# Written-out first tiles in windowed attention, a grouped norm and gate, an earlier first scatter

**Profile.** One profiled execution on the slowest core, in us unless ns is written; L12 is line 12 of the kernel. 1 busy time (PEld: TensorE's weight loads), 2 busy tenths in 40 slices (PEclk: granted clock), 3 DMA queues, 4 the chain that ended last, 5 costly groups with the idle time before them and its releaser, 6 DMA issues. The chain is left out here.

```text
span 2787.3 us, 77103 instructions
## 1 busy us (share of the span) xinstructions
PE 2293.2 (82%) x28724; PEld 1666.6 (60%) x28724; DVE 1887.3 (68%) x4634; ACT 1465.3 (53%) x4092; POOL 1193.3 (43%) x1220
## 2 busy tenths in 40 slices
PE   2999998999869999996899988999874472996175
PEld 1777685777656777775577766777673251655143
DVE  5777556788555555555778756878566862996882
ACT  2888635888336666665688834888532012332011
POOL 1777415777103333331677713777300182110056
PEclk9999999999989999998999999999995585997577
DMA  2111111111102222222111110111013032002012
GB/s 80 35 33 33 25 39 29 33 33 35 52 6 61 59 57 60 56 58 72 33 33 36 33 39 21 33 33 33 17 34 86 10 42 40 2 2 61 0 28 33
DMA packets 100123, 104.71 MB, mean 38 GB/s; under 512 B 19632, under 2 KB 78000, under 8 KB 98992
## 3 DMA queue, kind: packets, MB, share of 16 engines
q1 hardware_dynamic: 88496, 91.43, 12.7%
q0 software_dynamic: 11264, 8.40, 2.3%
HBM read 27.54 MB, written 12.58 MB: 14 GB/s over the span
## 5 line engine op out<-in xcount | busy, mean ns | idle before, releaser
L606 POOL TENSOR_TENSOR t<-t 128x256 f32<-128x256 f32 x256 | 180.6, 727 | 440.3 <-DVE t L517 440.3
L620 POOL TENSOR_TENSOR t<-qn,comb 128x512 f32<-128x512 f32 x256 | 321.8, 1279 | 0.0
L922 POOL TENSOR_TENSOR qk<-t 128x512 f32<-128x512 f32 x128 | 161.8, 1285 | 355.5 <-issue 294.9
L474 ACT ACTIVATE prob<-psS,negmax 128x128 f32<-128x128 f32 x1024 | 279.3, 392 | 0.1
L526 DVE COPY kRs<-psS 128x512 f32<-128x512 f32 x128 | 88.5, 692 | 212.9 <-PE psS L332 212.9
L873 DVE TENSOR_TENSOR t<-psF,comb 128x1024 f32<-128x1024 f32 x128 | 155.7, 1218 | 99.2 <-PE psF L703 95.0
L1793 POOL DMA_INDIRECT xg<-yd,idx x64 | 62.9, 983 | 331.7 <-DVE idx L1929 314.0
L517 DVE TENSOR_TENSOR t<-psF,comb 128x512 f32<-128x512 f32 x256 | 173.7, 679 | 19.7 <-PE psF L309 13.8
L606 POOL TENSOR_TENSOR qk<-t 128x256 f32<-128x256 f32 x256 | 183.3, 740 | 0.0
L481 ACT COPY probT<-psPO 128x512 f32<-128x512 f32 x256 | 148.9, 583 | 62.1 <-PE psPO L361 61.0
L534 DVE TENSOR_REDUCE ss<-sq 128x8 f32<-128x512 f32 x256 | 172.6, 674 | 9.8 <-ACT sq L434 9.8
(11 more groups left out here) (307 smaller groups left out, 6210.8 us busy)
## 6 DMA issues: line engine op xcount, KB each, us to landing
VA<-V SPq DMA_DIRECT2D x256, 130.0 KB, 2.4
VW<-V SPq DMA_DIRECT2D x256, 65.0 KB, 2.2
VW<-V SPq DMA_DIRECT2D x256, 32.5 KB, 1.9
comb<-in_rope_a SPq DMA_DIRECT2D x4, 1024.0 KB, 6.5
yd<-Z SPq DMA_DIRECT2D x2, 2048.0 KB, 9.2
WA<-in_wqkv SPq DMA_DIRECT2D x4, 768.0 KB, 4.2
E<-in_ew SPq DMA_DIRECT2D x2, 1024.0 KB, 7.2
acc<-X SPq DMA_DIRECT2D x1, 2048.0 KB, 15.6
```

Of the source, the lines that this page charges most:

```text
L474: last = nc.scalar.activation(prob[:, q, s, :], psS[:, q, s * P:(s + 1) * P], ACT.Exp, bias=negmax[:, q, s:s + 1])
L606: return nc.gpsimd.tensor_tensor(out[:, a, :, 32 * h:32 * h + 32], x[:, a, :, 32 * h:32 * h + 32], y[:, a, :, 32 - 32 * h:64 - 32 * h], AL ...
L620: last = nc.gpsimd.tensor_tensor(out[:, 1], qn[:, 1], comb[:, u % TPB, x, 1].unsqueeze(1) .to_broadcast([P, HG, HD]), ALU.mult)
L922: last = nc.gpsimd.tensor_tensor(qk2[:, u % 2, :, :, 32 * h:32 * h + 32], t1[:, :, :, 32 * h:32 * h + 32], t2[:, :, :, 32 - 32 * h:64 - 32 ...
```

**Timings so far.**

| what | value |
|---|---|
| time, median of 3 | 2793.79 us |
| profiled execution's own time / its span | 2789.08 us / 2787.3 us |
| mean granted TensorE clock | 0.912 |
| busy: TensorE / VectorE / ScalarE / GpSimd | 82% / 68% / 53% / 43% |
| first windowed layer: prep block, first to last start | 44.92 to 47.71 us |
| first windowed layer: first transpose of attention | 48.16 us |
| one gate round in steady state (L1608 to the next L1608) | 3.31 us (2563.21 to 2566.52) |
| granted clock, 2556 to 2601 us (second gate) | 0.50 |
| granted clock, 2656 to 2787 us (second mixture's experts) | 0.80 |
| first mixture: last of the loads issued / first gate transpose | 2096.31 / 2098.63 us |

**Computes.**

```python
x = x + 0.5 * ffn(layernorm(x), ...)      # two layers of windowed attention + gated MLP
x = x + attn(layernorm(x), ...)           # sliding attention
x = x + 0.5 * ffn(layernorm(x), ...)
x = x + 0.5 * moe(layernorm(x), ...)      # 8 experts
x = x + linear_attn(layernorm(x), ...)
x = x + 0.5 * moe(layernorm(x), ...)

# inside each windowed layer
q, k, v = split(shift_token(x) @ wqkv)    # 8 heads of 64
q, k = rotary_xpos(l2norm(q) * qs, l2norm(k) * ksc)
x = x + local_attention(q, k, v) @ wo     # window 64, looks one window back
h = layernorm(shift_token(x)) * lg + lb;  h = h @ w1 + b1 ...

# inside each moe
scores = (x_flat @ Wg.T).T                # 8 x 4096
top_vals, token_idx = top_k(scores, 512); token_w = softmax(top_vals)
y = experts(x_flat[token_idx]) * token_w[..., None]
out = zeros.at[token_idx].add(y)
```

**Modification.**

`windowed_prep` is gone. Its scaling of the tables runs on VectorE inside the attention block after the first copy; its bias products and folded weights run in the last two turns. The turns before 0 are written out on TensorE, ScalarE and VectorE with tile 0's keys ahead of its queries, and GpSimd takes tile 0's keys first. In the mixture, `layernorm`, the wait for loads and `gate` become one block `norm_gate` that works in four groups of 8 tiles; the power for 1/sqrt is on GpSimd; the gate weights are replicated 16 times into `wrep`, so that one 512-column product makes the spread scores, which are transposed back to get the narrow ones. In the experts, expert 0's scatter comes before the third gather, with its products and output rows moved up on TensorE and VectorE.

```diff
+                    def bias_mm():
+                        after(pe, "q_sq", NT - 1)
+                        after(pe, "q_cos", NT - 1)
+                        after(pe, "q_sin", NT - 1)
+                        for c in range(2 * HC):
+                            last = nc.tensor.matmul(psF[:, 0, c:c + 1], W1[:, c, :], lb[:], start=True, stop=True)
+                        last.then_inc(prep_mm, 1)
+
+                    h_turn(0)
+                    k_mm(0)
+                    q_mm(0)
+                    h_turn(1)
+                    v_mm(0)
+                    q_mm(1)
+                    k_mm(1)
+                    h_turn(2)
+                    v_mm(1)
+                    k_turn(0)
+                    q_turn(0)
+                    q_mm(2)
+                    for i in range(NT + 1):
                         if inside(i + 2):
                             k_mm(i + 2)
-                        if inside(i):
+                        if inside(i) and i > 0:
                             k_turn(i)
                         if inside(i + 3):
                             h_turn(i + 3)
                         if inside(i - 1):
                             values(i - 1)
+                        if i == NT:
+                            bias_mm()
                         if inside(i):
                             scores(i)
...
+                    h_copy(0)
+                    squares(0, 1, "k")
+                    log(0, 1, "k")
+                    rnorm(0, 1, "k")
+                    squares(0, 0, "q")
+                    h_copy(1)
+                    log(0, 0, "q")
+                    rnorm(0, 0, "q")
+                    for i in range(-1, NT + 1):
...
+                    tables = comb[:].rearrange("p t x a d -> p (t x) (a d)")
+                    h_copy(0)
+                    nc.vector.tensor_tensor(tables, tables, qkrow[:].rearrange("p a d -> p (a d)").unsqueeze(1)
+                                            .to_broadcast([P, 2 * TPB, 2 * HD]), ALU.mult).then_inc(prep, 1)
+                    sums(0, 1, "k")
+                    floor(0, 1, "k")
+                    k_norm(0)
+                    dve.wait_ge(prep, p0 + 1)
+                    rotary(0, 1, t2, "q_sin", "q_sum")
+                    dve.wait_ge(W["q_sq"], base["q_sq"] + 1)
+                    rotary(0, 0, t1, "q_cos", "q_done")
+                    h_copy(1)
+                    sums(0, 0, "q")
+                    floor(0, 0, "q")
+                    for i in range(-1, NT + 1):
+                        if i == 0:
+                            kT_copy(0)
                         if inside(i + 2):
                             rotary(i + 2, 1, t2, "q_sin", "q_sum")
-                        if inside(i):
+                        if inside(i) and i > 0:
                             kT_copy(i)
...
+                        if i == NT - 1:
+                            nc.vector.tensor_scalar(W1g[:], W1[:], lg[:], None, ALU.mult)
+                        if i == NT:
+                            dve.wait_ge(prep_mm, p0 + 1)
+                            nc.vector.tensor_tensor(b1f[:], b1c[:], psF[:, 0, 0:2 * HC], ALU.add)
...
-                    for u in range(NT):
+                    pool.wait_ge(prep, p0 + 1)
+                    k_rotary(0)
+                    k_sum(0)
+                    q_sum(0)
+                    q_scale(0)
+                    for u in range(1, NT):
                         q_sum(u)
                         k_rotary(u)
                         q_scale(u)
...
-        def gate(target):
-
-            rounds = NT // 4
+        def norm_gate(target, ahead):
+
+            rounds, groups = NT // 4, NT // 8
+            mixes = n_m["mix"]
             with nc.Block() as block:
                 @block.sync
                 def _(sp):
-                    sp.dma_start(yd.rearrange("(t p) c -> p t c", p=P), Z[:]).then_inc(stored, 16)
+                    fetch(sp, ahead)
                     sp.dma_start(target.rearrange("(t p) c -> p t c", p=P), X[:]).then_inc(stored, 16)
-                    n_store[0] += 32
+                    for g in range(groups):
+                        sp.wait_ge(M["normed"], rounds * mixes + 2 * g + 2)
+                        sp.wait_ge(M["normed_a"], rounds * mixes + 2 * g + 2)
+                        sp.dma_start(yd.rearrange("(t p) c -> p t c", p=P)[:, 8 * g:8 * g + 8], Z[:, 8 * g:8 * g + 8, :]
+                                     ).then_inc(stored, 16)
+                    n_store[0] += 16 * (groups + 1)
+
+                @block.gpsimd
+                def _(pool):
+                    for g in range(groups):
+                        ts = slice(8 * g, 8 * g + 8)
+                        pool.wait_ge(M["var"], groups * mixes + g + 1)
+                        nc.gpsimd.tensor_scalar(tmpa[:, ts], var[:, ts], 1e-5, None, ALU.add).then_inc(M["eps"], 1)
+                        pool.wait_ge(M["eps"], groups * mixes + g + 1)
+                        nc.gpsimd.tensor_tensor(rstd[:, ts], tmpa[:, ts], mhalf[:].to_broadcast([P, 8]), ALU.pow).then_inc(M["rstd"], 1)
 
                 @block.tensor
                 def _(pe):
                     def turn(r):
+                        pe.wait_ge(M["normed"], rounds * mixes + r + 1)
+                        pe.wait_ge(M["normed_a"], rounds * mixes + r + 1)
                         reach(pe, "gT", r - 1)
                         for j in range(4):
                             last = nc.tensor.transpose(psS[:, r % 2, j * P:(j + 1) * P], Z[:, 4 * r + j, :], idt[:])
                         last.then_inc(M["turn"], 1)
 
                     def scores(r):
-                        reach(pe, "gT", r + 1)
-                        reach(pe, "wide", r - 1)
+                        if mixes == 0 and r == 0:
+                            pe.wait_ge(M["wrep"], 1)
+                        pe.wait_ge(M["gT"], rounds * mixes + r + 1)
+                        reach(pe, "S", r - 1)
+                        nc.tensor.matmul(psF[:, r % 2, :], wrep[:], gt[:, r % 2, :], start=True, stop=True).then_inc(M["g"], 1)
+
+                    def rows(r):
+                        pe.wait_ge(M["S"], rounds * mixes + r + 1)
+                        reach(pe, "SC", r - 1)
                         for j in range(4):
-                            last = nc.tensor.matmul(psP[:, r % 2, j * EX:(j + 1) * EX], gt[:, r % 2, j * P:(j + 1) * P],
-                                                    wgT[:], start=True, stop=True)
-                        last.then_inc(M["g"], 1)
-
-                    def rows(r):
-                        reach(pe, "wide", r + 1)
-                        reach(pe, "S", r - 1)
-                        for j in range(4):
-                            last = nc.tensor.transpose(psF[:, r % 2, j * P:(j + 1) * P],
-                                                       wide[:, r % 2, j, :], idt[:])
-                        last.then_inc(M["rep"], 1)
+                            last = nc.tensor.transpose(psP[:, r % 2, j * P:(j + 1) * P], S[:, (4 * r + j) * P:(4 * r + j + 1) * P], idt[:])
+                        last.then_inc(M["rows"], 1)
 
                     for r in range(rounds + 2):
                         if r < rounds:
@@ -1620,34 +1672,88 @@
                 @block.scalar
                 def _(act):
                     def turned(r):
-                        reach(act, "turn", r + 1)
+                        act.wait_ge(M["turn"], rounds * mixes + r + 1)
                         reach(act, "g", r - 1)
                         nc.scalar.copy(gt[:, r % 2, :], psS[:, r % 2, :]).then_inc(M["gT"], 1)
 
-                    def rows(r):
-                        reach(act, "rep", r + 1)
+                    def spread(r):
+                        act.wait_ge(M["g"], rounds * mixes + r + 1)
                         nc.scalar.copy(S[:, 4 * P * r:4 * P * (r + 1)], psF[:, r % 2, :]).then_inc(M["S"], 1)
 
-                    for r in range(rounds + 2):
+                    def normed(r):
+                        act.wait_ge(M["shift"], groups * mixes + r // 2 + 1)
+                        for t in (4 * r + 2, 4 * r + 3):
+                            last = nc.scalar.activation(Z[:, t, :], X[:, t, :], ACT.Identity, bias=tmpb[:, t:t + 1], scale=rstd[:, t:t + 1])
+                        last.then_inc(M["normed_a"], 1)
+
+                    normed(0)
+                    for r in range(rounds + 1):
+                        if r + 1 < rounds:
+                            normed(r + 1)
                         if r < rounds:
                             turned(r)
-                        if r >= 2:
-                            rows(r - 2)
+                        if r >= 1:
+                            spread(r - 1)
 
                 @block.vector
                 def _(dve):
-                    if n_m["mix"] == 0:
-                        nc.vector.tensor_copy(value[:, :, :, 0], tokh[:].rearrange("p (t e) -> p t e", e=EX))
```

(120 more changed lines are left out.)

**Estimate beforehand.** Chains of dependent steps were taken to bound the attention ramps, the norms with their TensorE-bound gates, and the experts' starts. Gains of 20 + 18 + 2 = 40 us gave 2754 us, range 2737 to 2771.

**Outcome.** Run time went down by 0.68%.

The changed kernel takes 2773.01 us (median of 4 runs, 2770.71 to 2775.96) against 2792.53 us for the kernel before (4 runs, 2791.03 to 2797.43): 19.5 us less by the medians, a ratio of 0.9932 with a 95% interval of 0.9917 to 0.9947. The forecast was 2754 us, 2737 to 2771. The way was right, the size was half. Of the 23 executions of the kernel before that stand beside the first three experiments, one took 8384.81 us at a granted clock of 0.455; no ratio here uses it.

The account below looks back on a forecast made before the run.

Parts of the forecast that it names:

- Norm and gate: Both mixtures: working by groups starts the first tiles after about 5.5 us; 14 us less in the second, 4 in the first.
- the eight rounds: Second mixture's gate: 3.8 us a round at the half clock, a gain of 9 us; 2.3 at the full, near 20.
- Ramp of the windowed attention: Start of each of four attentions: scaling off the front, GpSimd about 4 us earlier; 5 us a layer, 20 in all.
- the 2.28 us scaling of the tables: Attention ramp: it leaves the front, running while the first transpose and key product do; part of 5 us a layer.
- Experts: Start of the experts in both mixtures: first output ready about 1 us before GpSimd's 7.31 us wait ends; 2 us less.

Follow-up runs that it names:

- the first three experiments: Joined norm and gate alone, attention part alone, and attention part with tile 1's keys and copies earlier, each against the kernel before: ratios 0.9914, 0.9985, 0.9987.

**Why the prediction had the direction right and the size wrong.**

The measured gain is 19 us (2792.53 to 2773.01 us, ratio 0.9932; 19.5 by the medians), against a forecast of 40. Its main cause is the joined norm and gate: with that block alone the kernel took 2767.89 us against 2792.02, and in the traces of the whole change it is worth 15.4 us in the second mixture (45.7 to 30.4 us) and 2.7 us in the first (45.9 to 43.2), 18.1 together.

**Norm and gate, forecast 18 us (14 and 4).** The sum came out and the earlier start was right, but the size of the rounds was luck. In the second mixture the first transpose comes 5.9 us behind the first statistics, as forecast (5.5), where 17.6 us went by before; that is 11.6 of the 15.4 us. For the eight rounds I had 3.8 us each at the half clock or 2.3 at the full one and took the middle without a reason. They took 24.4 us, 3.1 each, for a reason that the forecast didn't price: 0.91 of the full clock was granted from 2552 to 2570 us, where the old gate ran at 0.50 throughout, but only 0.58 in the seven microseconds before, and TensorE stood 2.9 and 1.3 us for norms. No run shows that the wider product brought the full clock, and the ramp doesn't either: before, 1.00 was granted from 44.9 to 60.0 us, with the one-column products of the preparation at its start, and 0.50 around the 512-column product at 61.86. In the first mixture the first product waits for the loads until 2098.15 us, 2.2 us ahead of the old gate's first product (2100.39). The two terms missed by 1.4 and 1.3 us in opposite directions, which cancelled.

**Ramp of the windowed attention, forecast 5 us a layer and 20 in all.** This step failed, and it is most of the miss. What it said of GpSimd came true: its first work is 4.5 us earlier (55.94 to 51.48 us). But I took a tile's 6.3 us on GpSimd as what paces the ramp, and passed its earlier start on to the scores without following the waits between. With the attention part alone the kernel took 2786.63 us against 2792.02, 0.3 to 8 us less by the ratio's interval, and the scores of tile 0 came 1.2 us earlier, counted from the table scaling, in the mean of four layers (0.9 in the whole change). In between is a chain across four engines; its waits here are those of the whole change, first layer. GpSimd adds tile 0's query halves last among its sums, so VectorE waits 2.12 us to write tile 1's query product into the same buffer. ScalarE squares tile 1's queries behind it, and only then copies tile 0's values; TensorE waits 3.14 us for that copy, and tile 0's own transposes stand behind that turn. Taking tile 1's keys and copies earlier left this chain whole and gave nothing beyond the attention part (2788.72 us). Copying tile 0's values early on ScalarE and adding its query halves ahead of its key halves on GpSimd, on top of that, gave 2771.81 us against 2788.67, with the scores of tile 0 at 16.1 to 17.0 us behind the table scaling, 4.4 us a layer earlier than before. So nearly all of the 5 us a layer that I forecast was there, and this change's order didn't take it. Part of the 4.4 us is the clock, which then stayed at the full level from 50.0 to 62.5 us of the first ramp, where with the whole change it fell to 0.61 behind the 3.14 us wait; how much each link gave wasn't separated.

The forecast also said that the 2.28 us scaling of the tables would leave the front, and it did: the scaling starts at 45.51 us in both kernels, but the first key product now starts at 46.39 us beside it, where the old kernel's first product started at 49.74. Of these 3.3 us, 1.7 were left at the scores of tile 0 in that layer.

**Experts, forecast 2 us less.** Wrong in sign. They take 126.8 and 126.9 us instead of 124.1 and 124.2, 5.4 us more in all. The half clock that I put on the second half of expert 0's output was granted only for its first half: 0.50 from 2668 to 2676 us, 0.94 to 2678 and 1.00 to 2684 (kernel before, second mixture). I looked at when expert 0's output could be ready and forgot who else used VectorE's time: it makes the marks from which each expert's indices come, and the indices release the gathers. With expert 0's products moved ahead of those marks VectorE stands 3.7, 1.0 and 0.8 us, where it stood once for 2.56 before. The first output's scatter did start 1.3 us ahead of where the third gather had started, but behind it the fourth gather waits 5.09 us for indices where it had waited only for its own queue, and starts 3.5 us later. With the moved products alone the kernel took 2796.38 us against 2788.67 and the blocks 126.6 and 126.4 us; with GpSimd's order alone 2793.63 us (ratio 0.9998 to 1.0021) and 124.4 and 125.6 us. So most of the loss comes from the moved products; a share of GpSimd's order is open.

Replacing the two terms that failed gives the sum: 18 less, 4 less and 5 more is 17 us less, 2776 us, inside the interval of the measured ratio (15 to 23 us less). The two profiled executions differ by 13.1 us and the medians by 19.5; where the other 6 us lie isn't known.

**What to carry to other kernels.**

In the ramp of a software pipeline, don't pass an earlier start on one engine through to the end: follow each engine's order of work from that start to the first instruction of the steady state, and look for a later tile's work that stands ahead of this tile's on some engine, and for buffers with one slot that tie the two (waits of 2.12 and 3.14 us here). An engine whose work releases another's waits on the longest chain should not be made to wait, even when it isn't the busiest (in the second experts' block before, VectorE was busy for 74.70 of 124.10 us, GpSimd for 82.79 and TensorE for 85.89); moving a result earlier on it is only free if nothing behind it in its order is awaited (with the moved products alone the third gather waited 3.0 us longer). A serial norm ahead of a matmul stage is worth splitting into groups when the matmul stage can keep up (45.7 to 30.4 us in the second mixture), and loads that only a later stage needs should not stand between (VectorE waited 10.61 us for them in the first).

**What the runs showed of the hardware that I had not expected.**

One and the same ramp came out in two lengths, and TensorE's granted clock in it differed too. In the kernel before, with the same instructions, the scores of tile 0 start 21.8 and 22.0 us behind the table scaling in two layers and 20.3 in two. In the two long ones the query product of tile 2 took 2.05 and 1.87 us, with a clock of 0.50 and 0.56 granted around it; in the two short ones it took 1.10 at 1.00. Where the clock fell shifted from layer to layer and from kernel to kernel: with the attention as before and only the gate changed, the ramps were 20.0, 22.0, 22.0 and 22.0 us, with 1.00, 0.64, 0.53 and 0.58 around the same product. No two executions of one kernel were compared for it. The granted clock doesn't account for every long product: the first of the first ramp took 2.07 us (L309 at 49.74 us), and the view gives 1.00 from 49.7 to 51.6 us. A ramp of 20 us should be compared in several layers, not in one.

TensorE was almost always busy in the old gate and was granted the half clock all the same. In the second mixture it was busy for 12.73 of the 13.0 us from 2557 to 2570 us and 14.40 of the next 15.0, and was granted 0.50 in both; in the new block it was busy for 12.92 of 18.0 us and was granted 0.91. The two do other work there (the old one products of 8 columns, the new one of 512, transposes both), and no run separates what made the difference. The old gate, in the same columns as above:

```profile
2557.00:2570.00 13.00, 12.73 (x61) 12.54 (x62) 2.94 (x15) 4.10 (x7) 0.00 (x0) 0.50 0.93 262
2570.00:2585.00 15.00, 14.40 (x68) 13.60 (x67) 4.90 (x25) 5.12 (x9) 0.00 (x0) 0.50 0.19 54
```

The power for 1/sqrt on GpSimd took 1.68 us for 8 values a partition, where the addition just ahead took 0.24 us (timeline after, second mixture):

```profile
2542.19 0.24 POOL L1636 TENSOR_SCALAR tmpa<-var 128x8 f32<-128x8 f32 x1 [12.99 <-DVE var L1716]
2542.52 1.68 POOL L1638 TENSOR_TENSOR rstd<-tmpa,mhalf 128x8 f32<-128x8 f32 x1
```

VectorE's statistics of the next group ran meanwhile (1.64 us from 2542.02), and it then stood 0.57 us for this result.
